# Split projection weights in four slots of one part each, staged part by part

## The chip, the cores and the metric

The kernel runs on one core of a Trainium2 chip. The metric is the device time of one execution in microseconds (us), the median of several runs. Engines are named as in the profile: PE (TensorE; PEld its weight loads), DVE (VectorE), ACT (ScalarE), POOL (GpSimd), SP (SyncE, which here only issues transfers). Before the change the median of three runs was 4512.2 us (4511.21 to 4512.94).

## What is computed

The program is a chain of transformer blocks over x of 8 sequences of 512 tokens with 128 channels. All of the change lies in one block, a local transformer of six layers with 16 heads of 64, the longest stretch of the program. Of each layer only this matters here:

```python
def shift_tokens(t):
    a, s = jnp.split(t, 2, -1)
    s = jnp.pad(s, ((0, 0), (1, 0), (0, 0)))[:, :-1]
    return jnp.concatenate([a, s], -1)

def attn_layer(x, Wqkv, qs, ksc, Wo):        # Wqkv: 128 x 3072, x: 8 x 512 x 128
    qkv = x @ Wqkv
    q, k, v = jnp.split(qkv, 3, -1)
    ...
    q = l2norm(q) * qs
    k = l2norm(k) * ksc
    q = q * cos * scale + rotate_half(q) * sin * scale
    k = k * cos * inv + rotate_half(k) * sin * inv
    out = local_attention(q, k, v)           # each block of 32 sees itself and the 32 before
    return out @ Wo

def ffn_layer(x, g, bln, W1, b1, W2, b2):
    xn = (x - mu) / jnp.sqrt(var + 1e-05) * g + bln
    a, gate = jnp.split(xn @ W1 + b1, 2, -1)
    return a * jax.nn.gelu(gate, approximate=False) @ W2 + b2
```

Each layer has its own Wqkv, whose 3072 columns are three parts of 1024: q (part 0), k (part 1), v (part 2). The mixture-of-experts blocks of the program compute in plain fp32, before and after; the change does not touch them.

## The kernel before, in words

The local transformer is one phase. Its unit is a tile of 128 tokens: 4 tiles to a sequence, 32 to a layer, 192 in all. Five engines each run their own list of instructions, written out by hand, and are tied by semaphores; the order on each engine is that of the code. All of them walk through the same steps k, and in step k several tiles are under way: PE projects v of tile k+1 (`project_v`) and q and k of tile k+2 (`project_qk`, a=0 and a=1), makes the scores of tile k, and turns and weighs the values of tile k. The feed-forward part of the sequences before is woven in by t = k mod 4.

For precision the projection is made of three matmuls in fp32r. A weight W is kept as hi (W rounded to fp32r) and lo (W minus hi), and `product` adds x_hi·hi, x_hi·lo and x_lo·hi (L1332 to L1336). So each layer's Wqkv is split once:

- SP loads the whole layer, 1536 KB, into `stage` (`load_wqkv`, L1273 to L1275), in step 0 of the layer before, once that layer's own three splits are done.
- ACT writes hi by a copy (`split_weights`, L1557 to L1565) and DVE writes lo by a subtraction that reads both `stage` and hi (L1763 to L1767), part by part.
- There is one buffer of 3072 columns each for hi and lo. A part can be overwritten only when the last tile of the layer before has been projected with it. For layer L that is step 32L-3 for q and k: ACT and DVE split parts 0 and 1 at the end of their step 32L-3 (t = 1), and part 2 at the end of step 32L-2 (t = 2).
- PE waits for the split of a part ahead of its first use: parts 0 and 1 in `project_qk` of step 32L-2, part 2 in `project_v` of step 32L-1.

What DVE runs in a step, in order: `centre` (the maximum of the scores, L1773, and their difference to it, L1776), `products` for q and for k (L1786, two each), the sums of squares (L1792), `divide` (L1798, L1802), `add_output` (L1809), then what the feed-forward part wants (for t = 1 `ffn_add` and `ffn_stats`, L1837 and L1814 to L1821; for t = 2 `ffn_add`, L1837), and at a layer's end `scale_tables` (L1758 to L1760) and the splits. What ACT runs: the inverse norms (L1606, L1609), `copy_v` (L1585), `square` of q (L1590), the exponentials (L1578), `copy_out`, `square` of k, copies of turned tiles, then feed-forward work (for t = 2 y_hat, L1629), then the splits. POOL runs `normalise` (L1719, two instructions) and `rotate` (L1709, four) in each step. SP issues in step k the copies of tile k+1's values into their windows (`window_values`, L1297 to L1310), which wait for `copy_v`, and in some steps the loads.

Layers end five times inside the phase (L = 1 to 5). Each is called a boundary below; in the trace the first has its step 26 at 813.59 us, by the start of L1773.

Of the kernel before, what the change touches and what calls it, by code (L numbers as in the profile page):

```python
# [8 lines left out]
F32 = mybir.dt.float32  # L9
# [7 lines left out]
P = 128  # L17
# [1108 lines left out]
def local_transformer_phase(nc, g, name, w):  # L1126
# [20 lines left out]
    def body(ph):  # L1147
        sb = ph.sb
        stage = sb("stage", [P, 3 * INNER])
        wqkv_hi, wqkv_lo = (sb(n, [P, 3 * INNER], F32R) for n in ("wqkv_hi", "wqkv_lo"))  # L1150
        ys_hi, ys_lo = (sb(n, [P, 2, TOKENS], F32R) for n in ("ys_hi", "ys_lo"))
# [51 lines left out]
        q = {k: ph.sem(k) for k in (*per_tile, *per_seq)}  # L1203
        consts_loaded, wqkv_loaded, wo_loaded, ffn_loaded = (ph.sem(k) for k in ("consts_loaded", "wqkv_loaded", "wo_loaded", "ffn_loaded"))
        vals_loaded = [ph.sem(f"vals_loaded{i}") for i in range(2)]
        split_hi, split_lo = ph.sem("split_hi"), ph.sem("split_lo")
# [25 lines left out]
        def vals_at(m, seen):  # L1232

            own = sum(16 * 2 * BLOCKS for i in range(m % 2, m + 1, 2))
            return own + sum(16 * 2 for i in range(1 - m % 2, seen + 1, 2) if (i + 1) % TILES)

        def is_tile(m):
            return 0 <= m < ALL
# [24 lines left out]
        with nc.Block() as block:  # L1263

            @block.sync
            def _(sp):
# [5 lines left out]

                def load_wqkv(layer):  # L1273
                    sp.wait_ge(split_lo, 3 * layer)
                    sp.dma_start(stage[:], w["Wqkv"][layer]).then_inc(wqkv_loaded, 16)  # L1275

# [34 lines left out]

                load_wqkv(0)
                load_wo(0)
                load_ffn(0)
                for k in range(-2, ALL + 8):
                    layer, at = k // PER_LAYER, k % PER_LAYER
                    if 1 <= layer < LAYERS and at == 1:
                        load_wo(layer)
                    if is_tile(k + 1):
                        window_values(k + 1)  # L1320
                    if layer + 1 < LAYERS and at == 0 and k >= 0:
                        load_wqkv(layer + 1)
                    if 1 <= layer < LAYERS and at == 6:
                        load_ffn(layer)

            @block.tensor
            def _(pe):
# [3 lines left out]

                def product(out, hi, lo, d0, d1):  # L1332

                    nc.tensor.matmul(out, hi, wqkv_hi[:, d0:d1], start=True, stop=False)  # L1334
                    nc.tensor.matmul(out, hi, wqkv_lo[:, d0:d1], start=False, stop=False)  # L1335
                    return nc.tensor.matmul(out, lo, wqkv_hi[:, d0:d1], start=False, stop=True)  # L1336

# [32 lines left out]
                def project_v(m, k):  # L1370
# [8 lines left out]
                    for i in range(2):  # L1379
                        last = product(bank[:, VALUES[i], :], hi, lo, 2 * INNER + i * 512, 2 * INNER + (i + 1) * 512)  # L1380
                    last.then_inc(q["v_projected"], 1)

                def project_qk(m, a, k):
# [12 lines left out]
                    for i in range(2):  # L1396
                        c0 = a * INNER + i * 512
                        last = product(bank[:, QK[a][i], :], hi, lo, c0, c0 + 512)
                    last.then_inc(q["qk_projected"], 1)
# [153 lines left out]
            def _(act):  # L1553
# [3 lines left out]
                def split_weights(layer, part):  # L1557

                    cols = slice(part * INNER, (part + 1) * INNER)
                    act.wait_ge(wqkv_loaded, 16 * (layer + 1))  # L1560
                    if part < 2:
                        act.wait_ge(q["qk_projected"], tile("qk_projected", layer * PER_LAYER - 1))
                    else:
                        act.wait_ge(q["v_projected"], tile("v_projected", layer * PER_LAYER - 1))
                    nc.scalar.copy(wqkv_hi[:, cols], stage[:, cols]).then_inc(split_hi, 1)  # L1565

# [85 lines left out]
                for k in range(-2, ALL + 8):  # L1652
# [92 lines left out]
            def _(dve):  # L1745
# [17 lines left out]
                def split_weights(layer, part):  # L1763

                    cols = slice(part * INNER, (part + 1) * INNER)
                    dve.wait_ge(split_hi, 3 * layer + part + 1)
                    nc.vector.tensor_tensor(wqkv_lo[:, cols], stage[:, cols], wqkv_hi[:, cols].bitcast(F32), ALU.subtract).then_inc(split_lo, 1)  # L1767

# [73 lines left out]
                for k in range(-2, ALL + 8):  # L1842
# [24 lines left out]
                    if is_tile(k + 3) and (k + 3) % PER_LAYER == 0 and k > 0:  # L1867
                        scale_tables((k + 3) // PER_LAYER)
                        split_weights((k + 3) // PER_LAYER, 0)
                        split_weights((k + 3) // PER_LAYER, 1)  # L1870
                    if is_tile(k + 2) and (k + 2) % PER_LAYER == 0 and k > 0:
                        split_weights((k + 2) // PER_LAYER, 2)

# [580 lines left out]
```

## Time and profile before

| | us |
|---|---|
| median of three runs | 4512.2 (4511.21 to 4512.94) |
| the profiled execution, its time | 4524.18 |
| the profiled execution, its span from the first to the last instruction | 4522.3 |
| busy PE / PEld | 4022.2 / 3247.3 |
| busy DVE / ACT / POOL | 3109.3 / 2597.1 / 2416.1 |

The page divides the span into 40 slices. From the fourth to the thirty-first, the local transformer, PE is busy 90% or more in every slice but the fourth. An average over the span doesn't show a short stretch such as a boundary; for these the timeline is read, in which each line is one instruction or a run of like ones: start, length, engine, line, what it writes from what, and in brackets the idle time before it and what ended that.

### The profile page before, as it was taken

Reading aid. Unit: us, or ns where it says so; the run is one execution under the profiler, and the core shown is the slowest. Engines: PE = TensorE matmul, PEld = TensorE weight load, DVE = VectorE, ACT = ScalarE, POOL = GpSimd, SP = SyncE. Lnnn points to the kernel's source line nnn. Section 1 sums busy time; section 2 is a strip of 40 time slices with the busy share of each in tenths; the row PEclk is TensorE's granted clock in tenths of the full one; section 3 lists DMA queues with packets and bytes.
Section 4 is the critical chain, followed back from the end, with each engine's and each line's share of the span. In section 5 each row is a group of like instructions: output and inputs, shape, how many; then the busy total and the mean of one; then the engine's idle time right before and its main releaser. Section 6 shows DMA issues by size and latency. Waiting matters only on the chain. (4 is left out here: it accounts for less than half of the span.)

```text
span 4522.3 us, 165982 instructions
## 1 busy us (share of the span) xinstructions
PE 4022.2 (89%) x70454; PEld 3247.3 (72%) x70454; DVE 3109.3 (69%) x5297; ACT 2597.1 (57%) x4169; POOL 2416.1 (53%) x1973
## 2 busy tenths in 40 slices
PE   6896999999999999999999999999999767667666
PEld 5885777777777777777777777777777447557456
DVE  4556777877788777877778777777776463273452
ACT  3333666566665666666666666666665436555445
POOL 3335666656666566656665666656654117516126
PEclk9997999999999999999999999999999878868878
DMA  1003222232222222222222322222222021312122
GB/s 27 0 0 88 66 72 68 58 86 75 69 68 79 73 69 70 68 79 72 72 68 74 76 73 65 70 63 75 65 71 52 10 63 44 79 55 53 32 67 80
DMA packets 214404, 281.81 MB, mean 62 GB/s; under 512 B 58942, under 2 KB 103908, under 8 KB 212932
## 3 DMA queue, kind: packets, MB, share of 16 engines
q1 hardware_dynamic: 199940, 249.88, 20.9%
q0 software_dynamic: 9536, 19.55, 1.6%
q8 instruction: 551, 9.03, 0.9%
q10 hardware_dynamic: 4224, 2.10, 0.2%
q14 instruction: 153, 1.25, 0.1%
HBM read 55.01 MB, written 18.28 MB: 16 GB/s over the span
## 5 line engine op out<-in xcount | busy, mean ns | idle before, releaser
L1709 POOL TENSOR_TENSOR local_normed<-local_rot,local_sines 128x512 f32<-128x512 f32 x768 | 954.0, 1278 | 781.4 <-PE local_bank L1417 776.8
L1719 POOL TENSOR_TENSOR local_normed<-local_normed,local_inv_norm 128x1024 f32<-128x1024 f32 x384 | 733.9, 1933 | 260.1 <-ACT local_inv_norm L1609 260.1
L1786 DVE TENSOR_TENSOR local_rot<-local_bank,local_table 128x1024 f32<-128x1024 f32 x384 | 470.3, 1225 | 333.7 <-ACT local_squares L1590 327.0
L1334 PE MATMUL local_bank<-local_wqkv_hi,local_ys_hi 128*128 128x512 f32 x1152 | 501.1, 435 | 36.6 <-issue 24.8
L1786 DVE TENSOR_TENSOR local_sines<-local_bank,local_table 128x1024 f32<-128x1024 f32 x384 | 466.4, 1215 | 0.0
L1792 DVE TENSOR_REDUCE local_norm<-local_squares 128x16 f32<-128x1024 f32 x384 | 464.1, 1209 | 0.0
L1336 PE MATMUL local_bank<-local_wqkv_hi,local_ys_lo 128*128 128x512 f32 x1152 | 457.8, 397 | 0.0
L1335 PE MATMUL local_bank<-local_wqkv_lo,local_ys_hi 128*128 128x512 f32 x1152 | 455.9, 396 | 0.5 <-issue 0.5
L1590 ACT ACTIVATE local_squares<-local_bank 128x1024 f32<-128x1024 f32 x384 | 396.0, 1032 | 102.0 <-PE local_bank L1336 102.0
L1585 ACT COPY local_v_tile<-local_bank 128x1024 f32<-128x1024 f32 x192 | 194.8, 1014 | 395.2 <-PE local_bank L1336 395.1
L1773 DVE TENSOR_REDUCE local_top<-local_bank 128x16 f32<-128x1024 f32 x192 | 234.8, 1223 | 266.9 <-PE local_bank L1365 266.6
L1455 PE MATMUL local_bank<-local_att_t,local_wo 128*128 128x128 f32 x3072 | 394.4, 281 | 4.7 <-ACT local_att_t L1614 1.2
L1455 PEld LDWEIGHTS local_bank<-local_att_t,local_wo 128*128 128x128 f32 x3072 | 361.1, 193 | 31.6 <-issue 9.6
L1417 PE MATMUL local_bank<-ident,local_normed 128*128 128x128 f32 x3072 | 373.2, 275 | 5.1 <-POOL local_normed L1719 3.9
L1443 PEld LDWEIGHTS local_bank<-local_vals,local_probs_t 64*32 64x32 f32 x24576 | 272.5, 105 | 139.0 <-issue 125.7
L1443 PE MATMUL local_bank<-local_vals,local_probs_t 64*32 64x65 f32 x24576 | 342.9, 225 | 16.6 <-issue 14.0
L1417 PEld LDWEIGHTS local_bank<-ident,local_normed 128*128 128x128 f32 x3072 | 333.2, 141 | 24.8 <-POOL local_normed L1719 5.7
L1365 PE MATMUL local_bank<-local_k_t,local_q_t 64*32 64x64 f32 x24576 | 297.5, 226 | 20.0 <-issue 19.6
L1365 PEld LDWEIGHTS local_bank<-local_k_t,local_q_t 64*32 64x32 f32 x24576 | 259.5, 105 | 72.1 <-issue 71.2
L1334 PEld LDWEIGHTS local_bank<-local_wqkv_hi,local_ys_hi 128*128 128x128 f32 x1152 | 219.6, 191 | 87.9 <-issue 39.3
L1802 DVE TENSOR_TENSOR local_att<-local_bank,local_inv_sum 128x512 f32<-128x512 f32 x384 | 265.5, 691 | 13.2
L1336 PEld LDWEIGHTS local_bank<-local_wqkv_hi,local_ys_lo 128*128 128x128 f32 x1152 | 219.2, 190 | 51.8 <-issue 0.7
(400 smaller groups left out, 8076.3 us busy)
## 6 DMA issues: line engine op xcount, KB each, us to landing
local_vals<-local_v_tile SPq DMA_DIRECT2D x1152, 130.0 KB
local_vals<-local_v_tile SPq DMA_DIRECT2D x672, 65.0 KB
local_stage<-in_L_ffn_Wqkv SPq DMA_DIRECT2D x6, 1536.0 KB
moe_w<-in_L_ffn_W SPq DMA_DIRECT2D x3, 2048.0 KB, 10.0
x_rows<-moe_rows SPq DMA_DIRECT2D x24, 256.0 KB, 4.9
moe_w<-y_rows SPq DMA_DIRECT2D x24, 256.0 KB, 5.1
local_wo<-in_L_ffn_Wo SPq DMA_DIRECT2D x6, 512.0 KB, 8.2
moe_taken<-x_rows,moe_take POOLq DMA_INDIRECT x149, 2.6
```

The lines of the kernel that those rows point to most:

```text
L1334: nc.tensor.matmul(out, hi, wqkv_hi[:, d0:d1], start=True, stop=False)
L1335: nc.tensor.matmul(out, hi, wqkv_lo[:, d0:d1], start=False, stop=False)
L1336: return nc.tensor.matmul(out, lo, wqkv_hi[:, d0:d1], start=False, stop=True)
L1365: last = nc.tensor.matmul(bank[b * BLOCK:(b + 1) * BLOCK, SCORES[odd], c * WIN:(c + 1) * WIN], q_t[rows, c, b * BLOCK:(b + 1) * BLOCK], k_ ...
L1417: last = nc.tensor.transpose(bank[:, QK_TURN[a][j // 4], j % 4 * P:(j % 4 + 1) * P], normed[:, (8 * a + j) * P:(8 * a + j + 1) * P], g.ide ...
L1443: last = nc.tensor.matmul(bank[b * BLOCK:(b + 1) * BLOCK, WEIGHED[i][odd], j * (HD + 1):(j + 1) * (HD + 1)], probs_t[rows, c, b * BLOCK:(b ...
L1455: last = nc.tensor.matmul(bank[:, WO_BANK, 0:P], wo[:, c, :], att_t[:, c, :], start=(c == 0), stop=(c == CH - 1))
L1590: nc.scalar.activation(squares[:, a * INNER:(a + 1) * INNER], two(QK[a]), ACT.Square).then_inc(q["squared"], 1)
L1709: last = nc.gpsimd.tensor_tensor(of_heads(normed, a)[:, :, to], of_heads(rot, a)[:, :, to], of_heads(sines, a)[:, :, of], ALU.add)
L1719: nc.gpsimd.tensor_tensor(of_heads(normed, a), of_heads(normed, a), inv_norm[:, a * HEADS:(a + 1) * HEADS].unsqueeze(2).to_broadcast([P, H ...
L1786: last = nc.vector.tensor_tensor(of_heads(out, a), src, table[:, m % TILES, row, :].unsqueeze(1).to_broadcast([P, HEADS, HD]), ALU.mult)
L1792: nc.vector.tensor_reduce(norm2[:, cols], of_heads(squares, a), AX, ALU.add).then_inc(q["norms_ready"], 1)
```

## The change

`stage` shrinks to one part (1024 columns). hi and lo become four slots of one part each, and the part of a layer goes into slot (3·layer + part) mod 4, so that one slot is always free for the coming layer's part 0. The parts are then loaded and split one at a time:

- Part 0 of layer L is split at the end of step 32L-6 (t = 2), part 1 at the end of step 32L-3 as before, part 2 at the end of step 32L-2 as before. Part 1 waits for the last q projection of the layer before, part 2 for its last k projection.
- SP loads 512 KB at a time: part 0 in step 0 of the layer before, part 1 in step 32L-5, part 2 in step 32L-2, each after the split of the part before it, which frees `stage`.
- In layer 0 the three parts are loaded at once, parts 1 and 2 into `probs_t` and `scores`, which are not yet in use; each has a semaphore of its own.

```diff
-        stage = sb("stage", [P, 3 * INNER])
-        wqkv_hi, wqkv_lo = (sb(n, [P, 3 * INNER], F32R) for n in ("wqkv_hi", "wqkv_lo"))
+        SLOTS = 4
+        stage = sb("stage", [P, INNER])
+        wqkv_hi, wqkv_lo = (sb(n, [P, SLOTS, INNER], F32R) for n in ("wqkv_hi", "wqkv_lo"))
...
+        def slot_of(layer, part):
+            return (3 * layer + part) % SLOTS
+
+        def staged(layer, part):
+            if layer == 0 and part:
+                return probs_t[:].rearrange("p c t -> p (c t)") if part == 1 else scores[:].rearrange("p c a k -> p (c a k)")
+            return stage[:]
+
+        def splits_at(k):
+            out = []
+            for part, ahead in ((0, 6), (1, 3), (2, 2)):
+                if k > 0 and is_tile(k + ahead) and (k + ahead) % PER_LAYER == 0:
+                    out.append(((k + ahead) // PER_LAYER, part))
+            return out
...
-                def load_wqkv(layer):
-                    sp.wait_ge(split_lo, 3 * layer)
-                    sp.dma_start(stage[:], w["Wqkv"][layer]).then_inc(wqkv_loaded, 16)
+                def load_wqkv(layer, part):
+                    if layer:
+                        sp.wait_ge(split_lo, 3 * layer + part)
+                    sp.dma_start(staged(layer, part), w["Wqkv"][layer][:, part * INNER:(part + 1) * INNER]).then_inc(wqkv_loaded if layer else first_loaded[part], 16)
...
                     if layer + 1 < LAYERS and at == 0 and k >= 0:
-                        load_wqkv(layer + 1)
+                        load_wqkv(layer + 1, 0)
+                    for split, part in splits_at(k - 1):
+                        if part < 2:
+                            load_wqkv(split, part + 1)
...
# ACT, split_weights
-                    act.wait_ge(wqkv_loaded, 16 * (layer + 1))
-                    if part < 2:
-                        act.wait_ge(q["qk_projected"], tile("qk_projected", layer * PER_LAYER - 1))
+                    if layer:
+                        act.wait_ge(wqkv_loaded, 16 * (3 * layer - 2 + part))
                     else:
-                        act.wait_ge(q["v_projected"], tile("v_projected", layer * PER_LAYER - 1))
-                    nc.scalar.copy(wqkv_hi[:, cols], stage[:, cols]).then_inc(split_hi, 1)
+                        act.wait_ge(first_loaded[part], 16)
+                    if part:
+                        act.wait_ge(q["qk_projected"], tile("qk_projected", layer * PER_LAYER - 1, part))
+                    elif layer:
+                        act.wait_ge(q["v_projected"], tile("v_projected", (layer - 1) * PER_LAYER - 1))
+                    nc.scalar.copy(wqkv_hi[:, slot_of(layer, part)], staged(layer, part)).then_inc(split_hi, 1)
...
# ACT and DVE, at the end of each step
-                    if is_tile(k + 3) and (k + 3) % PER_LAYER == 0 and k > 0:
-                        split_weights((k + 3) // PER_LAYER, 0)
-                        split_weights((k + 3) // PER_LAYER, 1)
-                    if is_tile(k + 2) and (k + 2) % PER_LAYER == 0 and k > 0:
-                        split_weights((k + 2) // PER_LAYER, 2)
+                    for layer, part in splits_at(k):
+                        split_weights(layer, part)
```

PE's `product` takes the slot as an argument; DVE's `split_weights` subtracts within the same slot. Nothing else changes: the buffers take the same room together, and the matmuls, copies and subtractions are as many and as large as before.

## Rows read from the trace of the kernel before

**Rows 1.** The page: busy time of the engines, share of the span, instructions.

```profile
PE 4022.2 (89%) x70454; PEld 3247.3 (72%) x70454; DVE 3109.3 (69%) x5297; ACT 2597.1 (57%) x4169; POOL 2416.1 (53%) x1973
```

**Rows 2.** Timeline of DVE over plain steps 25 to 27 (start, length, [idle before]).

```profile
797.33 1.23 DVE L1773 TENSOR_REDUCE local_top<-local_bank 128x16 f32<-128x1024 f32 x1 [0.75 <-PE local_bank L1365]
...
827.45 0.48 DVE L1837 SCALAR_TENSOR_TENSOR XH<-local_bank,local_ln,XH 128x256 f32<-128x256 f32 x1
830.20 1.23 DVE L1773 TENSOR_REDUCE local_top<-local_bank 128x16 f32<-128x1024 f32 x1 [2.27 <-PE local_bank L1365]
831.46 1.22 DVE L1776 TENSOR_TENSOR local_scores<-local_bank,local_top 128x1024 f32<-128x1024 f32 x1
```

**Rows 3.** Timeline of DVE over the first boundary, steps 29 to 37.

```profile
861.47 1.23 DVE L1773 TENSOR_REDUCE local_top<-local_bank 128x16 f32<-128x1024 f32 x1 [0.83 <-PE local_bank L1365]
...
878.48 5.76 DVE L1767 TENSOR_TENSOR local_wqkv_lo<-local_stage,local_wqkv_hi 128x1024 fp32r<-128x1024 f32 x2
884.17 1.21 DVE L1773 TENSOR_REDUCE local_top<-local_bank 128x16 f32<-128x1024 f32 x1
...
896.67 0.47 DVE L1837 SCALAR_TENSOR_TENSOR XH<-local_bank,local_ln,XH 128x256 f32<-128x256 f32 x1
...
899.87 1.21 DVE L1773 TENSOR_REDUCE local_top<-local_bank 128x16 f32<-128x1024 f32 x1
...
933.87 1.22 DVE L1773 TENSOR_REDUCE local_top<-local_bank 128x16 f32<-128x1024 f32 x1 [0.75 <-PE local_bank L1365]
...
998.05 1.23 DVE L1773 TENSOR_REDUCE local_top<-local_bank 128x16 f32<-128x1024 f32 x1 [0.75 <-PE local_bank L1365]
```

**Rows 4.** Timeline of PE: a plain step's turned q and k; the first boundary.

```profile
835.20 1.94 PE L1417 MATMUL local_bank<-ident,local_normed 128*128 128x128 f32 x16
...
881.50 0.47 PE L1334 MATMUL local_bank<-local_wqkv_hi,local_ys_hi 128*128 128x512 f32 x1 [2.61 <-issue]
...
887.78 1.09 PE L1404 MATMUL local_bank<-ident,local_scores 128*128 128x128 f32 x8 [1.82 <-ACT local_scores L1578]
...
900.05 0.57 PE L1334 MATMUL local_bank<-local_wqkv_hi,local_ys_hi 128*128 128x512 f32 x1 [1.90 <-issue]
```

**Rows 5.** All DVE splits by their line: shortest/median/longest in ns, first and last start.

```profile
L1767 DVE TENSOR_TENSOR local_wqkv_lo<-local_stage,local_wqkv_hi x18: 1216/2919/2922, 373.6 to 2965.0; 128x1024 fp32r<-128x1024 f32 x18
```

**Rows 6.** Timeline of DVE: step 27 at boundary 4, the shortest idle of five.

```profile
2380.40 1.22 DVE L1773 TENSOR_REDUCE local_top<-local_bank 128x16 f32<-128x1024 f32 x1 [1.89 <-PE local_bank L1365]
```

**Rows 7.** Timeline of ACT: inverse norms and exponentials of step 27; part 2's copy.

```profile
827.11 0.23 ACT L1606 ACTIVATE local_log_norm<-local_norm2c 128x32 f32<-128x32 f32 x1 [0.90 <-POOL local_norm2c L1714]
...
833.10 1.05 ACT L1578 ACTIVATE local_scores<-local_scores 128x1024 f32<-128x1024 f32 x1
...
895.33 1.03 ACT L1565 CAST local_wqkv_hi<-local_stage 128x1024 fp32r<-128x1024 f32 x1
```

**Rows 8.** Timeline of POOL: normalise of steps 27 and 31, one pair each.

```profile
827.75 3.77 POOL L1719 TENSOR_TENSOR local_normed<-local_normed,local_inv_norm 128x1024 f32<-128x1024 f32 x2 [0.67 <-ACT local_inv_norm L1609]
...
896.97 4.74 POOL L1719 TENSOR_TENSOR local_normed<-local_normed,local_inv_norm 128x1024 f32<-128x1024 f32 x2 [0.67 <-ACT local_inv_norm L1609]
```

**Rows 9.** Timeline of SP: last window copies of step 30; a whole-layer load.

```profile
883.07 2.93 SPq L1305 DMA_DIRECT2D local_vals<-local_v_tile  x3
...
931.43 1.32 SPq L1275 DMA_DIRECT2D local_stage<-in_L_ffn_Wqkv  x1
```

**Rows 10.** Stretches: busy us of PE, PEld, DVE, ACT, POOL; granted clock, DMA share, GB/s.

```profile
900.30:903.70 3.40, 3.40 (x9) 2.61 (x9) 2.01 (x2) 0.91 (x2) 1.41 (x1) 0.50 0.00 0
1398.60:1402.00 3.40, 3.40 (x14) 2.90 (x13) 3.37 (x3) 1.02 (x1) 1.01 (x1) 0.50 0.64 179
...
934.50:936.00 1.50, 1.50 (x8) 1.21 (x8) 1.47 (x2) 0.55 (x1) 0.53 (x1) 1.00 0.93 385
```

**Rows 11.** DMA issues of 926 to 945 us: KB each, us to landing.

```profile
local_wo<-in_L_ffn_Wo SPq DMA_DIRECT2D x1, 512.0 KB, 8.2
```

**Rows 12.** Timeline of ACT at the phase's start: the three copies of layer 0.

```profile
372.36 2.94 ACT L1565 CAST local_wqkv_hi<-local_stage 128x1024 fp32r<-128x1024 f32 x3
```

More of the change, by code:

```diff
@@ L1204, in body @@
         consts_loaded, wqkv_loaded, wo_loaded, ffn_loaded = (ph.sem(k) for k in ("consts_loaded", "wqkv_loaded", "wo_loaded", "ffn_loaded"))
+        first_loaded = [ph.sem(f"first_loaded{i}") for i in range(3)]
         vals_loaded = [ph.sem(f"vals_loaded{i}") for i in range(2)]
@@ L1310, in window_values @@
                             sp.dma_start(vals[keys:keys + BACK, 1 - p, 0], v_tile[P - BACK:P, odd]).then_inc(vals_loaded[1 - p], 16)
-                load_wqkv(0)
+                for part in range(3):
+                    load_wqkv(0, part)
                 load_wo(0)
@@ L1330, in _, with product @@
                 pe.wait_ge(pads_ready, 2)
[L1332 to L1336, printed above, removed]
+                def product(out, hi, lo, slot, d0, d1):
+                    nc.tensor.matmul(out, hi, wqkv_hi[:, slot, d0:d1], start=True, stop=False)
+                    nc.tensor.matmul(out, hi, wqkv_lo[:, slot, d0:d1], start=False, stop=False)
+                    return nc.tensor.matmul(out, lo, wqkv_hi[:, slot, d0:d1], start=False, stop=True)
                 def ys_of(m):
@@ L1379, in project_v @@
                     for i in range(2):
-                        last = product(bank[:, VALUES[i], :], hi, lo, 2 * INNER + i * 512, 2 * INNER + (i + 1) * 512)
+                        last = product(bank[:, VALUES[i], :], hi, lo, slot_of(m // PER_LAYER, 2), i * 512, (i + 1) * 512)
                     last.then_inc(q["v_projected"], 1)
@@ L1396, in project_qk @@
                     for i in range(2):
-                        c0 = a * INNER + i * 512
-                        last = product(bank[:, QK[a][i], :], hi, lo, c0, c0 + 512)
+                        last = product(bank[:, QK[a][i], :], hi, lo, slot_of(m // PER_LAYER, a), i * 512, (i + 1) * 512)
                     last.then_inc(q["qk_projected"], 1)
@@ L1557, in split_weights @@
                 def split_weights(layer, part):
-                    cols = slice(part * INNER, (part + 1) * INNER)
-                    act.wait_ge(wqkv_loaded, 16 * (layer + 1))
-                    if part < 2:
-                        act.wait_ge(q["qk_projected"], tile("qk_projected", layer * PER_LAYER - 1))
-                    else:
-                        act.wait_ge(q["v_projected"], tile("v_projected", layer * PER_LAYER - 1))
-                    nc.scalar.copy(wqkv_hi[:, cols], stage[:, cols]).then_inc(split_hi, 1)
+                    if layer:
+                        act.wait_ge(wqkv_loaded, 16 * (3 * layer - 2 + part))
+                    else:
+                        act.wait_ge(first_loaded[part], 16)
[4 more added lines that the diff above has]
+                    nc.scalar.copy(wqkv_hi[:, slot_of(layer, part)], staged(layer, part)).then_inc(split_hi, 1)
                 def read_sequence(n):
@@ L1763, in split_weights @@
                 def split_weights(layer, part):
-                    cols = slice(part * INNER, (part + 1) * INNER)
+                    slot = slot_of(layer, part)
                     dve.wait_ge(split_hi, 3 * layer + part + 1)
-                    nc.vector.tensor_tensor(wqkv_lo[:, cols], stage[:, cols], wqkv_hi[:, cols].bitcast(F32), ALU.subtract).then_inc(split_lo, 1)
+                    nc.vector.tensor_tensor(wqkv_lo[:, slot], staged(layer, part), wqkv_hi[:, slot].bitcast(F32), ALU.subtract).then_inc(split_lo, 1)
                 def centre(m):
@@ L1868, in _ @@
                         scale_tables((k + 3) // PER_LAYER)
[L1869 to L1872, printed above, removed]
+                    for layer, part in splits_at(k):
+                        split_weights(layer, part)
     run_phase(nc, name, body)
```

## The prediction

> **What bounds the kernel now.** I read the page first: PE is busy 89% of the 4522.3 us, DVE 69% [rows 1]. That names PE as the bound of a plain step, but a step at a layer's end has limits of its own, so the second view is the timeline of DVE, first over a plain stretch, then over a boundary. The reader is to follow the start of `centre` (L1773), which comes once a step. In the plain steps it starts at 797.33 and, two steps on, at 830.20, 16.4 us a step, and DVE has idled 2.27 us for PE's scores before it [rows 2]: PE sets the pace. Four plain steps, 797.33 to 861.47, take 64.14 us [rows 2, 3]. The four steps of the first boundary, 861.47 to 933.87, take 72.40 [rows 3]: 8.3 us more, five times over some 41 us of the whole.
>
> Where the 8.3 us go is in the next two views. At 878.48 DVE starts two splits in a row, 5.76 us together, and `centre` of step 30 follows without a gap at 884.17, 22.7 us after that of step 29, where plain steps took 16.4 [rows 2, 3]. PE's timeline shows the same from the other side: it waits 2.61 us ahead of the q projection, which begins at 881.50, just as the first split ends (its label "issue" hides the semaphore of the split), and 1.82 us for the exponentials, which wait for `centre` [rows 4]. A step later it waits 1.90 us more for the split of part 2 [rows 4], which DVE leaves at 899.87 [rows 3]. So at a boundary DVE sets the pace, through splits that stand in front of `centre`.
>
> **The removed split, step 29.** The split of part 0 leaves the end of step 32L-3. Two splits take 5.76 us with 5.69 from the start of the first to the start of `centre` [rows 3]; one of them is half, 2.85 us, and the median of all eighteen, 2.92 us, agrees but for the overlap of two instructions [rows 5]. DVE then runs the one split from 878.48 to 881.4 and `centre` starts at 881.3, not 884.17. Does anything else hold it? The scores were there: PE had left them and was already waiting at the q projection. After the change PE finds the q weights split long before and does that projection in the time in which it waited 2.61 us. What is late next is the same chain, `centre`, exponentials, turned scores: PE's wait of 1.82 us there stays, since both ends move. PE's waits show that DVE's chain leads from 884.17 to 899.87, so that whole chain, the split of part 2 and PE's wait of 1.90 us behind it move up by 2.85 us. Five boundaries: 14.2 us off. ACT's copy for part 0 goes too, one of some 1 us; ACT then waits for PE anyway, so nothing is counted for it.
>
> **The added split, step 26.** The same pair of instructions now ends step 32L-6, a step with t = 2 as step 30 is, so step 30 is its pattern. There `ffn_add` starts at 896.67, the split of part 2 follows and `centre` starts at 899.87, 3.20 us after `ffn_add` [rows 3]. In step 26 `ffn_add` starts at 827.45, so `centre` of step 27 would start at 830.65 instead of 830.20. In other words the split fills the idle time of DVE and overshoots by 2.72 us less that idle time [rows 2, 3]: 0.45 us at the first boundary, and 0.83 where the idle time is shortest of the five, 1.89 us [rows 6]. Then comes more cover: `centre` ended at 832.68 [rows 2], and the exponentials that wait for it started at 833.10 [rows 7], held by the square ahead of them on ACT, so 0.42 us of each overshoot is free. What is left is 0.03 us at the first boundary and 0.41 at the worst. I take 0.14 for each of the five, between these and nearer to the lower since the other three idle times are 2.07 us or more, 0.7 us in all; the ends are 0 and 2.1, and 4.2 if the cover on ACT were gone. ACT's copy of 1.03 us lies in the 0.90 us in which ACT waits for POOL's guarded norms [rows 7], so at worst 0.1 us of it shows, ahead of the inverse norms. POOL's normalise takes 4.74 beside a split where it takes 3.77 alone [rows 8]; it would end at 832.5, and PE turns its result at 835.20 [rows 4], so that costs nothing.
>
> The split is 1.22 us at its shortest, at the phase's start, and 2.92 beside POOL [rows 5]: it starts just after normalise does and seems to wait for its first instruction, and the second one of normalise then waits for the split, which is why the pair is 1.0 longer [rows 8]. The Trainium skill (SBUF — State Buffer, Who interferes with whom) says that a DVE instruction with two SBUF inputs and a GpSimd instruction that reads SBUF exclude each other, whichever starts first. The trace agrees. By that rule the added split costs 1.2 us of DVE where it happens to start before normalise, and then the 0.7 above is 0; it also speaks against the change, as the split only moves from beside one normalise to beside another.
>
> **Loads and waits.** The whole-layer load at step 0 of a layer shrinks to a third; the load stands at 931.43 [rows 9], and the four steps after it, 933.87 to 998.05, take 64.18 us, as plain ones do [rows 3], so nothing is gained. The load of part 1 is issued in step 32L-5 and wanted two steps, some 30 us, later: nothing. The load of part 2 is the tight one. SP can issue it only in step 32L-2, behind the window copies, whose last issue ends at 886.00 [rows 9]. ACT wants it at 895.33 less 2.85 = 892.5 [rows 7]. It has 6.5 us. ACT would wait with the inverse norms and `copy_v` of the next tile queued behind it, and DVE's split and PE's v projection behind that. Bounds for 512 KB: the whole-layer load moved at 385 GB/s [rows 10], which is 1.4 us, and its issue took 1.32 [rows 9]: 2.7 us from below. From above, the 512 KB of Wo took 8.2 us to land [rows 11], though in shorter pieces and queued behind a 1536 KB load. I take 3 to 4 us, as the nearer row by kind is the load of the same weights, so the price is nothing; at 8.2 it is 1.7 us for each boundary, 8.5 in all. SP's own new wait, for the split of part 1, is over at 881.4, before its window copies are issued, and behind the load stand only the next window copies, which wait for the next `copy_v`. At the phase's start the three loads of layer 0 are issued early, and ACT reaches its first split at 372.36 with no idle time ahead of it [rows 12], so the weights had landed by then; the two more issues on SP come early and delay only what waits longer. Nothing.
>
> **The clock.** Each of the five boundaries has one stretch of 3.4 us in which the granted clock falls to 0.5, that is from 2.4 to 1.2 GHz, after one of PE's waits. In three of them it falls while PE waits for DVE anyway (as at 1398.60), in two during the v projection (as at 900.30) [rows 10], where half a clock costs half of the stretch, 1.7 us, at most. The change takes out the long wait of 2.61 us and leaves those of 1.8 and 1.9, so where the clock falls afterwards is open: never (3.4 us gained), as now (0), or each time in the v projection (5.1 lost). I take 0, the row's own count.
>
> **Sum.** 14.2 - 0.7 = 13.5 us off. The profiled execution took 4524.18 us and would take 4510.7; the median of the runs stood 12 us below that, 4512.2, and since the steps removed are the same in both, I predict 4512.2 - 13.5 = 4498.7 us. With the clock's ends and those of the overshoot it is a gain between 17.6 (14.2 + 3.4) and 7.0 (14.2 - 2.1 - 5.1): 4494.6 to 4505.2.
>
> **Rivals.**
> - *The load of part 2 is late by a little.* Price as above, 8.5 us against 13.5: 4507. For it: the 8.2 us of Wo. Against: its short pieces and its place in the queue.
> - *The added split costs in step 26 what it saves in step 29.* Then 4512. For it: the split takes its 2.9 us beside POOL in either place, and if the delay of POOL's second normalise reached PE, the step would pay in full. Against it: 2.27 us of idle time [rows 2] and 2.7 us between normalise's end and PE's use.
> - *Slower.* The load of part 2 holds ACT's queue. From a landing of 6.5 us on each us is paid by ACT, DVE and PE alike, five times; the gain is eaten at 2.7 us more, 9.2 us, and at 11 us the kernel is 9 us slower: 4521. Nothing of that size is in the trace for 512 KB.
>
> **How the numbers follow.** The forecast with either fate of the clock: 0.78. The late load: 0.10. No saving: 0.07. Slower: 0.05. A measurement of this kernel can tell about 0.2%, 9 us, from no change; the forecast lies beyond it but for the last 2 us of its range, both middle rivals inside. So faster 0.78, same 0.17, slower 0.05. The range takes in the forecast with its bounds and the late load, with half a microsecond for the runs: 4494 to 4508.
>
> **What would show it.** Right: `centre` of step 30 comes 19.8 us after that of step 29, not 22.7; no wait ahead of the q projection; the split at the end of step 26 some 2.9 us long, followed at once by `centre`, and step 27 no longer than before; four boundary steps of some 69.5 us. Wrong: ACT idle ahead of its third split, released by a DMA; step 26 or 27 longer by 2 us; PE at half clock in every v projection at a boundary.

## The result

The changed kernel takes 4495.7 us (median of six runs, 4484.8 to 4502.0), the kernel before, measured beside it, 4512.1 us (median of six): a ratio of 0.9959, 95% interval 0.9948 to 0.9970. Applied to the 4512.2 us from which the prediction started that is 4493.7 us, a gain of 18.5 us with an interval from 13.5 to 23.5. The forecast was 4498.7, a gain of 13.5; the measured time lies 0.3 us beyond the lower end of the range. (The median of the six runs by itself, 4495.7, lies inside it.) The same two kernels were compared three times more, with ratios of 0.9967, 0.9953 and 0.9956. As a plain difference of the means of the runs, the four gains are 17.1, 13.5, 20.7 and 18.4 us, 17.4 on average.

The page of the changed kernel, its span and its busy times, to be held against [rows 1]:

```profile
span 4491.7 us, 165994 instructions
...
PE 4010.6 (89%) x70454; PEld 3240.4 (72%) x70454; DVE 3106.2 (69%) x5297; ACT 2599.0 (58%) x4169; POOL 2421.2 (54%) x1973
```

The instructions are as many as before and the busy times within 0.3% of it: nothing was taken out, only moved. What moved is in the timeline of DVE (start, length, idle time before), the counterpart of [rows 2, 3]:

```profile
821.36 0.48 DVE L1860 SCALAR_TENSOR_TENSOR XH<-local_bank,local_ln,XH 128x256 f32<-128x256 f32 x1
821.76 2.88 DVE L1790 TENSOR_TENSOR local_wqkv_lo<-local_stage,local_wqkv_hi 128x1024 fp32r<-128x1024 f32 x1
824.56 1.21 DVE L1796 TENSOR_REDUCE local_top<-local_bank 128x16 f32<-128x1024 f32 x1
...
855.46 1.22 DVE L1796 TENSOR_REDUCE local_top<-local_bank 128x16 f32<-128x1024 f32 x1 [0.74 <-PE local_bank L1390]
872.51 2.93 DVE L1790 TENSOR_TENSOR local_wqkv_lo<-local_stage,local_wqkv_hi 128x1024 fp32r<-128x1024 f32 x1
875.36 1.21 DVE L1796 TENSOR_REDUCE local_top<-local_bank 128x16 f32<-128x1024 f32 x1
888.98 2.76 DVE L1790 TENSOR_TENSOR local_wqkv_lo<-local_stage,local_wqkv_hi 128x1024 fp32r<-128x1024 f32 x1
891.66 1.21 DVE L1796 TENSOR_REDUCE local_top<-local_bank 128x16 f32<-128x1024 f32 x1
```

The reader is to see three splits, one in each of steps 26, 29 and 30, where before there were none, two and one. `centre` of step 30 (875.36) comes 19.90 us after that of step 29 (855.46); before it was 22.7. In step 26 `centre` follows the split at once, 3.20 us after `ffn_add`.

PE's timeline, the counterpart of [rows 4]:

```profile
871.27 0.50 PE L1359 MATMUL local_bank<-local_wqkv_hi,local_ys_hi 128*128 128x512 f32 x1
...
875.49 0.50 PE L1359 MATMUL local_bank<-local_wqkv_hi,local_ys_hi 128*128 128x512 f32 x1 [0.30 <-DVE local_wqkv_lo L1790]
...
878.97 1.09 PE L1428 MATMUL local_bank<-ident,local_scores 128*128 128x128 f32 x8 [1.82 <-ACT local_scores L1604]
879.96 3.31 PE L1441 MATMUL local_bank<-ident,local_normed 128*128 128x128 f32 x16
...
891.84 0.47 PE L1359 MATMUL local_bank<-local_wqkv_hi,local_ys_hi 128*128 128x512 f32 x1 [0.98 <-issue]
```

The wait of 2.61 us ahead of the q projection is gone; 0.30 us are left ahead of the k projection, which now is the first to want a fresh split. The 1.82 us for the exponentials stand as before at this boundary. The next line, the turned q and k, takes 3.31 us where a plain step has 1.94 [rows 4]: here the granted clock fell to 0.5 at 880.33, during step 30, where the kernel before had it in step 31, in the v projection [rows 10].

**Where the gain lies.** A single pair of profiles doesn't say it: their times, 4524.18 and 4493.53, differ by 30.7 us, nearly twice the difference of the medians, and 9 of these lie in plain steps that the change doesn't touch. So the step lengths, from one start of `centre` to the next, were added up over the five boundaries, for the steps 24 to 35 counted from a layer's start (step 26 gets the added split, step 29 loses one), in every kernel's trace. Column heads are steps, and each figure is the sum over the five boundaries. The kernels e1 to e9 are the experiments described below. In us, with the ratio of the runs beside them:

| kernel | 25 to 27 | 29 | 30, 31 | 33 | other five | sum | ratio [95%] |
|---|---|---|---|---|---|---|---|
| before | 236.8 | 114.2 | 164.0 | 80.3 | 399.6 | 994.8 | |
| before, again | 236.6 | 114.6 | 166.9 | 83.5 | 398.7 | 1000.3 | 1.0002 [0.9990, 1.0013] |
| changed | 238.7 | 99.9 | 162.5 | 80.4 | 398.9 | 980.3 | 0.9959 [0.9948, 0.9970] |
| changed, second | 238.2 | 100.2 | 165.1 | 79.6 | 399.3 | 982.4 | 0.9967 [0.9954, 0.9980] |
| changed, third | 236.7 | 99.5 | 164.3 | 79.7 | 400.3 | 980.5 | 0.9953 [0.9940, 0.9966] |
| changed, fourth | 237.8 | 99.6 | 165.4 | 80.5 | 397.9 | 981.1 | 0.9956 [0.9939, 0.9973] |
| e1 early split, whole load | 237.2 | 100.8 | 165.2 | 81.9 | 398.2 | 983.3 | 0.9970 [0.9962, 0.9979] |
| e2 loads by part alone | 236.0 | 114.2 | 164.1 | 79.3 | 398.5 | 992.1 | 0.9996 [0.9987, 1.0004] |
| e3 split in step 25 | 237.6 | 100.7 | 163.6 | 79.2 | 398.9 | 979.9 | 0.9965 [0.9952, 0.9977] |
| e4 no later splits | 237.0 | 85.9 | 154.2 | 78.6 | 398.0 | 953.7 | 0.9904 [0.9886, 0.9923] |
| e5 five slots | 237.1 | 85.9 | 163.8 | 78.5 | 398.2 | 963.5 | 0.9930 [0.9918, 0.9943] |
| e6 five slots, tables later | 237.6 | 78.3 | 175.3 | 79.2 | 399.4 | 969.8 | 0.9937 [0.9925, 0.9950] |
| e7 split after `centre` | 236.5 | 86.3 | 176.4 | 80.5 | 398.6 | 978.3 | 0.9956 [0.9944, 0.9969] |
| e8 before, load in step 2 | 235.8 | 114.9 | 164.1 | 80.1 | 399.6 | 994.5 | 0.9990 [0.9981, 0.9999] |
| e9 as e1, load in step 2 | 236.8 | 99.6 | 162.5 | 79.2 | 399.6 | 977.8 | 0.9965 [0.9951, 0.9978] |

The two traces of before have a mean sum of 997.6, the four of the changed kernel 981.1: 16.5 us, close to the 17.4 of the runs. By columns: the added split +1.2, the removed one -14.6, steps 30 and 31 -1.1, step 33 -1.9, the rest 0. The two terms that the prediction priced come to -13.4; it had said -13.5. The other 3 us stand in two columns for which it had put 0.

### The profile page after: what moved, and what is told of

Same layout as the page of the kernel before. It is cut to its first block and busy times, and to the rows that moved or that the text cites. A ratio compares the mean times of both kernels' runs of the same rounds, so it can differ in the third digit from the quotient of the medians.

```text
span 4491.7 us, 165994 instructions
## 1 busy us (share of the span) xinstructions
PE 4010.6 (89%) x70454; PEld 3240.4 (72%) x70454; DVE 3106.2 (69%) x5297; ACT 2599.0 (58%) x4169; POOL 2421.2 (54%) x1973
## 5 line engine op out<-in xcount | busy, mean ns | idle before, releaser
L1809 DVE TENSOR_TENSOR local_rot<-local_bank,local_table 128x1024 f32<-128x1024 f32 x384 | 470.3, 1225 | 325.5 <-ACT local_squares L1616 318.7
```

The lines of the kernel that those rows point to most:

```text
L1809: last = nc.vector.tensor_tensor(of_heads(out, a), src, table[:, m % TILES, row, :].unsqueeze(1).to_broadcast([P, HEADS, HD]), ALU.mult)
```

## The experiments

Theory A, the prediction's: all of the gain is the order of the splits on DVE, and the loads by part give nothing. Theory B: the loads by part give some of it. Theory C: what goes beyond 13.5 us is only the scatter of runs.

**The changed kernel and the kernel before, measured again.** No edit.

> The changed kernel as it is, to fix the size of its gain. The sum of the prediction: ratio 0.9970 (13.5 us), boundary groups of four steps at some 69 us where the kernel before has 71.8. If the gain beyond the sum (16 to 18 us were seen) is the clock or scatter of plain steps: between 0.9955 and 0.9970, and this second trace shows the excess in other stretches than the first. If the loads by part bring it, the same stretches as in the first.

> The changed kernel once more. The sum: 0.9970. A gain beyond the sum that belongs to the change: 0.9960 again. Scatter: anywhere between, and the stretches that differ from the other two traces of it are the steps with a half clock and the phases that the change does not touch.

> The changed kernel on the same chip as the kernel before against itself. The sum: 0.9970 less the offset that the kernel before shows against itself; boundary groups of 68.2 us where the clock stays up, 1.3 to 1.4 us more in each boundary whose v projection falls into half a clock.

> The kernel before against itself, for a second trace and for the scatter of the comparison. If the first trace of it was slow by chance in its plain steps (2276 us where seven other traces have 2267 to 2273) and at its start: plain steps of 2267 to 2273 us here, boundary groups again 71.8, ratio 1.000 within 0.0015. Rival, plain steps and start are slower in the kernel before by themselves: some 2276 again.

The kernel before against itself gave 1.0002, with single runs from 4497.9 to 4514.9 us; the four comparisons of the changed kernel lie between 0.9953 and 0.9967. So a comparison of five or six runs can be off by some 4 us, and one and the same set of runs, the first, reads as 18.5 us by its ratio and as 16.4 by its medians. That is more than the half microsecond for which the prediction left room. Theory C can't be excluded by runs alone; the sums of the table above are what narrows it.

**Early split alone, loads alone.** e1 keeps the four slots and the split in step 26, but loads the whole layer into a `stage` of three parts, as before. For room it lets `xn` share the buffer of `y_hat`, with one more wait on ACT. e2 is the kernel before with its load cut in three.

```diff
# e1, against the changed kernel
-        stage = sb("stage", [P, INNER])
+        stage = sb("stage", [P, 3 * INNER])
...
-        xn = sb("xn", [P, TOKENS])
+        xn = y_hat
...
-                        load_wqkv(layer + 1, 0)
-                    for split, part in splits_at(k - 1):
-                        if part < 2:
-                            load_wqkv(split, part + 1)
+                        load_wqkv(layer + 1)
...
# e2, against the kernel before
-                        load_wqkv(layer + 1)
+                        load_wqkv(layer + 1, 0)
+                    for part, ahead in ((1, 5), (2, 2)):
+                        if k > 0 and is_tile(k + ahead) and (k + ahead) % PER_LAYER == 0:
+                            load_wqkv((k + ahead) // PER_LAYER, part)
...
```

> Only the earlier split of part 0, in four slots; each layer is still loaded whole, in one transfer of 1536 KB (y_hat and xn share a buffer to make room, with one wait more on ACT that is long over). The sum: as fast as the changed kernel, within 2 us, ratio 0.997. Rival, the loads by part carry 3 to 5 us of the gain: slower than the changed kernel by that, ratio 0.998.

> Only the loads by part, at the times of the changed kernel, into a stage of three parts; the splits stay where they were before, hi and lo keep one buffer of three parts. The sum: as the kernel before, within 1 us, ratio 1.000, boundary groups 71.8 us. Rival, the loads by part carry 3 to 5 us: ratio 0.999. A late load of part 2 would show as a slower kernel and ACT waiting for a DMA ahead of its third copy.

e1 gave 0.9970, 13.5 us, with step 29 at 100.8 as in the changed kernel; e2 gave 0.9996, 1.8 us with an interval across zero, and its step 29 didn't move (114.2). Measured against the same runs of the kernel before, the changed kernel had 0.9967, 1.4 us more than e1. The split alone carries nearly all of the gain. What the loads add can't be read from these ratios, but the traces of e1 and of the kernel before show a wait that the changed kernel never has. PE and the transfer of Wo in the second trace of before, second boundary; SP's issues, PE's wait, and the transfer with its time from issue to landing:

```profile
1438.36 0.58 SPq L1275 DMA_DIRECT2D local_stage<-in_L_ffn_Wqkv  x1
1438.98 0.46 SPq L1279 DMA_DIRECT2D local_wo<-in_L_ffn_Wo  x1
...
1451.15 2.82 PE L1455 MATMUL local_bank<-local_att_t,local_wo 128*128 128x128 f32 x16 [1.99 <-DMA local_wo<-in_L_ffn_Wo]
...
local_wo<-in_L_ffn_Wo SPq DMA_DIRECT2D x1, 512.0 KB, 12.1
```

Wo is issued right behind the 1536 KB of the whole layer, lands 12.1 us later, at 1451.1, and PE has stood still for 1.99 us by then: step 33 of this boundary took 18.9 us. PE's waits for Wo over the whole run, in this trace and in e1's (us in total, times, longest):

```profile
PE local_bank L1455 <- DMA local_wo<-in_L_ffn_Wo: 2.5, 2, 2.0
```

```profile
PE local_bank L1471 <- DMA local_wo<-in_L_ffn_Wo: 3.0, 2, 2.0
```

In the first trace of before, which the prediction read, there is no such wait, but it was near. At the first and third boundary Wo took 8.2 us [rows 11], at the second and fourth 10.4. The second, SP's issue and landing, and PE's first matmul with Wo:

```profile
1447.12 0.46 SPq L1279 DMA_DIRECT2D local_wo<-in_L_ffn_Wo  x1
local_wo<-in_L_ffn_Wo SPq DMA_DIRECT2D x1, 512.0 KB, 10.4
...
1457.67 2.02 PE L1455 MATMUL local_bank<-local_att_t,local_wo 128*128 128x128 f32 x16
```

Wo landed at 1457.5, and PE wanted it 0.2 us later; at the fourth boundary the room was 0.2 us too. In the changed kernel Wo stands behind 512 KB and lands earlier, before PE wants it at 932.99:

```profile
921.84 1.45 SPq L1296 DMA_DIRECT2D local_stage<-in_L_ffn_Wqkv  x1
923.33 0.44 SPq L1300 DMA_DIRECT2D local_wo<-in_L_ffn_Wo  x1
...
local_wo<-in_L_ffn_Wo SPq DMA_DIRECT2D x1, 512.0 KB, 5.3
```

**The whole-layer load moved away from Wo.** e8 is the kernel before, e9 is e1, each with the load two steps later, behind Wo and not ahead of it.

```diff
-                    if layer + 1 < LAYERS and at == 0 and k >= 0:
+                    if layer + 1 < LAYERS and at == 2 and k >= 0:
```

> The kernel before with one edit: the whole-layer load is issued in step 2 of a layer instead of step 0, behind the load of Wo and not ahead of it. If the rest of the changed kernel's gain is that Wo no longer queues behind 1536 KB: Wo lands some 5 us after its issue instead of 8 to 9, PE never waits for it in step 33, the groups of steps 32 to 35 sum to some 317 us where whole loads have 319 to 321, ratio 0.9995 (2 us). Rival, Wo's landing is not what the groups differ by: 319 to 321 again, ratio 1.000.

> The earlier split of part 0 with whole-layer loads, as e1, but the whole load in step 2 of a layer, behind Wo. If the early split and the freed Wo are all of the change: as fast as the changed kernel, ratio 0.9960 to 0.9965, groups of steps 32 to 35 some 317 us, no wait of PE for a DMA there. Rival, the loads by part do more than free Wo: as e1, 0.997.

Wo of e8, all six loads, with the median landing:

```profile
local_wo<-in_L_ffn_Wo SPq DMA_DIRECT2D x6, 512.0 KB, 4.4
```

Wo lands after 4.2 to 5.6 us at these boundaries, and no wait for it is left in either trace. The three traces in which the whole layer stands ahead of Wo have that wait at four of twelve boundaries. So the place in the queue sets when Wo lands, and a late Wo can hold PE. What this is worth is not settled. Step 33 is 80.1 in e8 and 79.2 in e9, where the kernels with Wo behind the whole layer show 80.3, 83.5 and 81.9, and the others 78.5 to 80.5. But steps 32 to 35, by which the expectation was stated, sum to 319.0 in e8, which is the rival's figure, and to 317.7 in e9, which is the forecast's; the whole load ahead of Wo gave 318.7, 321.2 and 319.2, the four traces of the changed kernel 317.4 to 318.1. Step 34, in which the load now stands, is 82.1 in both, where the two traces of before have 81.7 and 81.3 and e1 has 80.6. By the runs e8 has 0.9990, 4.5 us with an interval from 0.5 to 8.6; e9, on another chip than e1, differs from it by 0.0005, within their intervals.

**Which of the two waits, the split or POOL.** e3 puts the split of part 0 in step 25, where it starts ahead of POOL's normalise and not behind it.

```diff
-            for part, ahead in ((0, 6), (1, 3), (2, 2)):
+            for part, ahead in ((0, 7), (1, 3), (2, 2)):
```

> As the changed kernel, but part 0 is split one step earlier, in step 32L-7 (t = 1), where DVE has no idle time ahead of the next centre but POOL's normalise starts 1.2 us later. If the subtraction costs 1.2 us when it starts ahead of normalise and 2.9 only behind it: 1.22 us long here, hidden by the 1.4 us in which the exponentials wait for ACT's square; same time as the changed kernel, 0.997. Rival, it is 2.9 us wherever POOL and DVE are both busy: centre 2.8 us late, 1.4 us for each boundary, 7 us slower than the changed kernel, 0.9985.

DVE and POOL of e3, step 25 of the first boundary:

```profile
807.91 1.22 DVE L1790 TENSOR_TENSOR local_wqkv_lo<-local_stage,local_wqkv_hi 128x1024 fp32r<-128x1024 f32 x1
809.05 1.22 DVE L1796 TENSOR_REDUCE local_top<-local_bank 128x16 f32<-128x1024 f32 x1
```

```profile
808.09 1.94 POOL L1747 TENSOR_TENSOR local_rstd<-local_var_eps,minus_half 128x4 f32<-128x4 f32 x1 [1.61 <-DVE local_var_eps L1844]
810.00 3.77 POOL L1742 TENSOR_TENSOR local_normed<-local_normed,local_inv_norm 128x1024 f32<-128x1024 f32 x2
```

All five splits take 1.22 us here, and normalise its plain 3.77. It is POOL's power that pays, 1.94 us for 128x4 elements, where it takes 1.04 to 1.14 in plain steps. So whichever of the two starts second waits. The Trainium skill (SBUF — State Buffer, Who interferes with whom) says so of a DVE instruction with two SBUF inputs and a GpSimd instruction that reads SBUF; the trace agrees. The time didn't follow: steps 25 to 27 sum to 237.6, the changed kernel's 237.85 on average, and the ratio, 0.9965 against 0.9953 on the same chip, is within both intervals. The shorter split stands in a step with less idle time on DVE: in the first trace of before DVE idles 0.00 to 0.06 us ahead of `centre` of step 26, and 1.89 to 2.58 ahead of that of step 27. That this takes back the 1.7 us saved on DVE is the likely reason; no run shows it by itself.

**What the split at step 29 still costs.** e7 moves DVE's split of part 1 behind `centre` of step 30. e5 takes a fifth slot (room again from `xn`), so that parts 0 and 1 are both split ahead of the boundary. e6 is e5 with the scale tables moved behind `centre` too. e4 leaves out all splits after layer 0, and with them the loads and waits for them; all layers are projected with the weights of layer 0, so it computes something else; it shows what would be gained if the later splits and loads cost nothing. The edits are shown in part.

```diff
# e5, against the changed kernel
-        SLOTS = 4
+        SLOTS = 5
...
-            for part, ahead in ((0, 6), (1, 3), (2, 2)):
+            for part, ahead in ((0, 10), (1, 6), (2, 2)):
...
# e6, against e5
                         centre(k)
+                    if is_tile(k + 2) and (k + 2) % PER_LAYER == 0 and k > 0:
+                        scale_tables((k + 2) // PER_LAYER)
...
-                    if is_tile(k + 3) and (k + 3) % PER_LAYER == 0 and k > 0:
-                        scale_tables((k + 3) // PER_LAYER)
# e7, against the changed kernel
                         centre(k)
+                    for layer, part in splits_at(k - 1):
+                        if part == 1:
+                            split_weights(layer, part)
...
-                        split_weights(layer, part)
+                        if part != 1:
+                            split_weights(layer, part)
# e4, against the changed kernel
-            return (3 * layer + part) % SLOTS
+            return part
...
             out = []
+            return out
...
-                    if layer + 1 < LAYERS and at == 0 and k >= 0:
-                        load_wqkv(layer + 1, 0)
...
```

> As the changed kernel, but DVE runs the split of part 1 behind the centre of step 30 instead of ahead of it. centre then starts 2.8 us earlier. With the exclusion of POOL's normalise the split starts at the second of its two instructions, waits for it and ends some 1.9 us later than in the changed kernel; PE's k projection waits for that: at most 0.4 us for each boundary gained, 0.997. Rival, the split is 1.2 us there: 1.3 us for each boundary, 6 to 7 us faster than the changed kernel, 0.9955.

> Five slots: part 0 is split in step 32L-10 and part 1 in step 32L-6, part 2 as before (y_hat and xn share a buffer). If a split in front of the step 30 centre costs 2.85 us and one in a step with t = 2 next to nothing, the second move gives as much as the first: boundary groups of some 66 us, 13 us less than the changed kernel, ratio to the kernel before 0.994. Rival, step 30 is by then held by something else (PE's own work or the tables): under 5 us less than the changed kernel, ratio 0.996.

> Five slots as in e5, and the scale tables of the next layer move from ahead of the centre of step 30 to behind it, into the 1.5 us in which DVE waits for ACT's square. What is left at a boundary is the split of part 2: boundary groups of some 64.8 us, 5 us less than e5, ratio 0.992. Rival, the split of part 2 holds the boundary alone: as e5, 0.993.

> The loads and splits of layers 1 to 5 are left out, and layer 0's projection weights serve all six layers, so the projections of the later layers are another computation of the same size. This is what all later splits cost together: boundary groups of some 64.5 to 65.5 us (the scale tables remain), 31 to 36 us below the kernel before, ratio 0.992 to 0.993. With the sum, 13.5 of these are the changed kernel's. Rival, the boundary is slow for another reason than splits: groups stay above 67 us.

e7 took 13.5 us out of step 29 and put 12 into steps 30 and 31; its ratio, 0.9956, is that of the changed kernel on the same chip, 0.9953. That the rival had named 0.9955 says nothing for it: its condition, a split of 1.2 us, is not met, as the split takes 2.39 to 2.40 at all five boundaries. Behind `centre` the split stands ahead of the products and of PE's k projection, which now waits 2.17 us for it. DVE and PE of e7:

```profile
869.43 1.21 DVE L1796 TENSOR_REDUCE local_top<-local_bank 128x16 f32<-128x1024 f32 x1
...
871.82 2.40 DVE L1790 TENSOR_TENSOR local_wqkv_lo<-local_stage,local_wqkv_hi 128x1024 fp32r<-128x1024 f32 x1
874.14 1.21 DVE L1809 TENSOR_TENSOR local_rot<-local_bank,local_table 128x1024 f32<-128x1024 f32 x1
```

```profile
874.27 0.50 PE L1359 MATMUL local_bank<-local_wqkv_hi,local_ys_hi 128*128 128x512 f32 x1 [2.17 <-DVE local_wqkv_lo L1790]
```

e5 did take the next 14 us out of step 29 (85.9, which is e4's figure), and no other column gave them back. Step 22, where part 0 is now split, lies outside the table; the steps outside took 2072.3 us, in the changed kernel's four traces 2070.0 to 2076.3. The ratio is 0.9930 against the changed kernel's 0.9967 on the same chip, 4479.2 us. It is the fastest complete version, ahead of both kernels. From step 29 on, `centre` of e5 follows a split at one place only, at the end of step 30:

```profile
850.68 1.23 DVE L1797 TENSOR_REDUCE local_top<-local_bank 128x16 f32<-128x1024 f32 x1 [0.75 <-PE local_bank L1390]
...
867.72 1.21 DVE L1797 TENSOR_REDUCE local_top<-local_bank 128x16 f32<-128x1024 f32 x1
...
881.29 2.89 DVE L1791 TENSOR_TENSOR local_wqkv_lo<-local_stage,local_wqkv_hi 128x1024 fp32r<-128x1024 f32 x1
884.10 1.21 DVE L1797 TENSOR_REDUCE local_top<-local_bank 128x16 f32<-128x1024 f32 x1
```

e6 missed both expectations by its steps: its sum is 6.3 us worse than e5's, and step 30 takes 18.4 to 18.6 us at all five boundaries, in e5 15.7 to 16.4. (The ratios, 0.9937 and 0.9930, taken on two chips, don't separate the two.) Step 29 fell to 78.3, but the tables, 0.41 and 0.28 us each when they run ahead of `centre`, met normalise. DVE and POOL of e6:

```profile
874.04 0.98 DVE L1782 TENSOR_TENSOR local_table<-local_base,local_scales 128x256 f32<-128x256 f32 x1
874.94 1.99 DVE L1783 TENSOR_TENSOR local_table<-local_base,local_scales 128x128 f32<-128x128 f32 x1
876.86 0.28 DVE L1784 TENSOR_TENSOR local_table<-local_base,local_scales 128x128 f32<-128x128 f32 x1
```

```profile
872.83 3.95 POOL L1743 TENSOR_TENSOR local_normed<-local_normed,local_inv_norm 128x1024 f32<-128x1024 f32 x2
```

A table of 128x128 takes 1.99 us while the second instruction of normalise runs, seven times its own length, and the products wait behind it.

e4 sets the bound: 0.9904, 43 us, where 31 to 36 were expected, with a sum of 953.7 against 997.6. The changed kernel has 16.5 of these 44 us, e5 34.

## Why the prediction missed

**The removed split held.** Its chain, split, `centre`, exponentials, was put at 14.2 us off; step 29 lost 14.6. The wait ahead of the q projection went, and the 1.82 us stayed. The 1.90 us at the v projection were to stay too; at the first boundary they are 0.98. There the clock had fallen in step 30, so that PE came to the v projection later; at the same boundary of the fourth trace, where it had not yet fallen, PE waits 1.90 us.

**The added split held.** Put at 0.7 us in all, between 0 and 2.1; the columns 25 to 27 give 1.2. It is 2.88 us long behind normalise, and at the third boundary 1.22, where it starts at 1848.87 and normalise at 1849.06: both cases that the prediction named. That it costs in step 26 what it saves in step 29 is excluded by the same column.

**The load of part 2 was on time.** SP issues it at 879.36, and ACT's copy starts 6.5 us later with no idle time before it:

```profile
879.36 0.59 SPq L1296 DMA_DIRECT2D local_stage<-in_L_ffn_Wqkv  x1
```

```profile
884.36 1.65 ACT L1655 ACTIVATE local_y_hat<-local_y_tok,local_shift,local_rstd 128x128 f32<-128x128 f32 x4
885.91 1.03 ACT L1591 CAST local_wqkv_hi<-local_stage 128x1024 fp32r<-128x1024 f32 x1
```

At all five boundaries this copy has no idle time ahead of it. The five loads of part 2 land 3.8 to 4.0 us after their issue, at the upper end of the 3 to 4 that were taken. The two rivals that rest on a late load fall with it.

**The step that failed: "the whole-layer load ... so nothing is gained".** The prediction put this term at 0 from one boundary, whose next four steps took 64.18 us, "as plain ones do" [rows 3]. Plain steps were the wrong yardstick: the same four steps, 33 to 36, of the first boundary take 62.8 to 63.1 us in the four traces of the changed kernel, and 64.05 in the second trace of before. The number that spoke against it was in the text: the 8.2 us of Wo [rows 11] were read as a bound for another load, not as a sign that Wo itself comes late behind 1536 KB, and the same trace had 10.4 with 0.2 us to spare. In the place of 0 the runs show 1.9 us, step 33's column from 81.9 to 80.05: on average 0.9 of it at the first boundary, 1.2 at the second, and -0.3 at the other three together. The second boundary's is Wo: PE waits 1.99 us for it in the second trace of before, 2.5 us over all its boundaries, and 0 in the first; e1's trace has 3.0, and no trace with Wo ahead of that load, or behind a third of it, has any. The first boundary's 0.9 us is not Wo, which had landed 1.6 and 1.2 us before PE wanted it. PE waits there 0.51 and 0.79 us ahead of the second values product (L1443), for something that the profile doesn't name; e8 has that wait with 0.43 us, e9 and e2 don't. Its cause stays open.

**The clock was inside its bounds.** Forecast 0, between 3.4 gained and 5.1 lost; steps 30 and 31 gained 1.1 on average. A stretch of half clock in the v projection of a boundary, here in the fourth trace of the changed kernel (busy us of PE, PEld, DVE, ACT, POOL; granted clock), makes step 31 17.8 to 17.9 us long where it is 16.5 otherwise, so it costs 1.3 to 1.4, where the prediction had 1.7 at most:

```profile
888.00:891.40 3.40, 3.40 (x9) 2.55 (x9) 1.31 (x2) 1.70 (x2) 0.71 (x1) 0.50 0.00 0
```

It came at 2 and 4 of five boundaries in the two traces of before, and at 0, 2, 1 and 3 in the four of the changed kernel. With such a spread within one kernel it can't be said that the change made it rarer. The prediction's three fates for the clock left out a fourth: in 7 of the changed kernel's 20 boundaries it falls during step 30, as at 880.33 above, and the step then takes 16.3 us instead of 15.7.

**The range.** 13.5 for the splits, 1.9 for step 33 and 1.1 for the clock, which is chance as far as can be told, make 16.5. By itself that is 4495.7 and inside the range; the last 2 us to 18.5 are within the scatter that four comparisons show. The interval of the measured time, 4488.7 to 4498.7, just reaches the forecast. So the miss has two causes: the load's term, and half a microsecond for runs whose comparisons differ by up to 7 us (13.5 to 20.7). What stays open is how the 3 to 5 us beyond the forecast divide among Wo, the rest of step 33, the clock and scatter; only the wait for Wo was removed by an edit, and the step sums of e8 and e9 disagree on what that brings.

## What to carry to other kernels

- Before a transfer's term is set to nothing, look at everything that is issued behind it on the same queue and how much room its reader has. Here the first trace had no wait at any of its boundaries, with 0.2 us of room at two of them, and a second trace of the same kernel had two waits.
- Work that sets the pace at a seam belongs into the idle time of plain steps ahead of it. Here buffers decide how much can go: a fourth slot moved one of three splits and gave 17 us, a fifth moved two and gave 32.
- For the range of a blind forecast, the scatter of whole comparisons counts, not that of runs within one.

## What the chip showed that was not expected

- Wo's 512 KB landed 4.0 to 5.6 us after issue where no load of Wqkv stood just ahead of them on SP, 5.0 to 6.6 behind another 512 KB (the changed kernel's four traces), and 8.2 to 12.1 behind 1536 KB.
- Behind an instruction of POOL's normalise a table of 128x128 lost as much as a split of eight times its columns: it grew from 0.28 to 1.99 us, the split from 1.22 to 2.9. On POOL a power of 128x4 grew from 1.04 or 1.14 to 1.94 behind a split.
- Two profiles of one kernel, the one before, differ by 11 us in plain steps that run the same instructions (2082.7 and 2071.8 us over the steps outside the table).
